# Attention in a four-layer kernel: all batches prepared in the lead, and scores in slots of one head pair

### What does this kernel compute?

```python
def _L1_attn_ref(x, wq, bq, wk, bk, wv, bv, wo, bo):   # 16 heads of 16, SCALE = 256 ** -0.5
    b, t, d = x.shape
    h, hd = (NUM_HEADS, HEAD_DIM)
    q = (x @ wq + bq).reshape(b, t, h, hd).transpose(0, 2, 1, 3)
    k = (x @ wk + bk).reshape(b, t, h, hd).transpose(0, 2, 1, 3)
    v = (x @ wv + bv).reshape(b, t, h, hd).transpose(0, 2, 1, 3)
    scores = jnp.einsum('bhqd,bhkd->bhqk', q, k) * SCALE
    probs = jax.nn.softmax(scores, axis=-1)
    attn = jnp.einsum('bhqk,bhkd->bhqd', probs, v)
    attn = attn.transpose(0, 2, 1, 3).reshape(b, t, d)
    return attn @ wo + bo

x = x + _layernorm(_L1_attn_ref(_layernorm(x, axis=-1), ...), axis=-1)
```

### What does the change do?

The two groups of batch 0 are prepared first, as before. The other six groups, 84 units, are spread among the leading double tiles of maxima, which are now 60; H is computed by VectorE instead of GpSimd, an F unit is 256 columns wide instead of 512, and V and the rows of Q and K in DRAM have room for all four batches. The loop goes by slots: one pair's scores, in every odd slot the four heads' values of the step two slots back, one double tile of maxima. Output units are spread over other slots, and the shift row of a quad is turned 25 slots ahead of its scores.

```diff
-QSTEPS = HALVES * AT
-BSTEPS = QUADS * QSTEPS
-STEPS = BATCH * BSTEPS
+QSLOTS = 2 * HALVES * AT
+BSLOTS = QUADS * QSLOTS
+SLOTS_ALL = BATCH * BSLOTS
+OSLOTS = 2 * AT
 MTILES = 2 * AT * HALVES
-MLEAD = MTILES + 8
-TAIL = 12
+MLEAD = MTILES + 28
+VLAG = 2
+TAIL = 24
+def group_units(b, g):
+    units = [("T", b, g, k) for k in range(KD)]
+    units += [("F", b, g, n, k, x) for n in range(2) for k in range(KD) for x in range(2)]
+    return units + [("V", b, g, c) for c in range(GT)]
+def ahead_units(w):
+    rest = [u for i in range(HALVES, BATCH * HALVES) for u in group_units(*divmod(i, HALVES))]
+    return rest[len(rest) * w // MLEAD:len(rest) * (w + 1) // MLEAD]
-def extra_units(s):
+def extra_units(p):
...
+    if b < BATCH:
+        if r in (118, 120, 122, 124):
+            found += [("AT", b, (r - 118) // 2)]
+        if r in (121, 123, 125, 127):
+            found += [("Y", b, (r - 121) // 2)]
+    if b:
+        if r in (8, 12, 16, 20):
+            found += [("AT", b - 1, GT + (r - 8) // 4)]
+        if r in (10, 14, 18, 22):
+            found += [("Y", b - 1, GT + (r - 10) // 4)]
...
@@ sync
-            for quad in range(QUADS):
-                fill_slice(0, quad)
-            place_shift(0)
-            for b in range(BATCH):
...
+            fill_slice(0, 0)
+            fill_slice(0, 1)
+            keep_qk(1, 0)
+            fill_slice(0, 2)
+            keep_qk(1, 1)
+            fill_slice(0, 3)
+            for b in range(2, BATCH):
+                keep_qk(b, 0)
+                keep_qk(b, 1)
+            for q in range(BATCH * QUADS):
+                place_shift(q)
+                b, quad = divmod(q - 1, QUADS)
+                if q and b + 1 < BATCH:
+                    fill_slice(b + 1, quad)
@@ vector
+            def normed_x(n_th):
+                v.wait_ge(x_rstd, n_th + 1)
+                if n_th:
+                    b, g = divmod(n_th - 1, HALVES)
+                    v.wait_ge(ring_full, seat["T", b, g, KD - 1] + 1)
+                for c in range(GT):
+                    V.tensor_scalar(H[:, c, :], X[:, n_th, c, :], MVX[:, n_th, c, 0:1],
+                                    RSTDX[:, n_th, c:c + 1], ALU.subtract, ALU.mult
+                                    ).then_inc(h_ready, 1)
...
             for w in range(MLEAD):
+                for name in ahead_units(w):
+                    after = batch_groups(name[1], name[2]) + 1
+                    if name[0] == "F" and name[3:] == (0, 0, 0) and after < GROUPS:
+                        moments_x(after)
+                    if name[0] == "F" and name[3:] == (1, 0, 0) and after < GROUPS:
+                        normed_x(after)
                 maxima(w)
@@ tensor
+            def with_values(step):
+                q, kt = step // (HALVES * AT), step % AT
+                b, quad = divmod(q, QUADS)
+                read("S", 2 * step + 1)
...
             for w in range(MLEAD):
                 maxima(w)
+                for name in ahead_units(w):
+                    unit(name)
             unit(("SH", 0))
-            for s in range(STEPS + TAIL):
-                if s < STEPS:
-                    for pair in range(2):
-                        scores(s, pair)
-                        w = MLEAD + 2 * s + pair
-                        if w < MTILES * BATCH * QUADS:
-                            maxima(w)
-                if 0 < s <= STEPS:
-                    with_values(s - 1)
-                for name in extra_units(s):
+            for p in range(SLOTS_ALL + TAIL):
+                if p < SLOTS_ALL:
+                    scores(p)
+                if p % 2 and VLAG <= p < SLOTS_ALL + VLAG:
+                    with_values((p - VLAG) // 2)
+                if p + MLEAD < MTILES * BATCH * QUADS:
+                    maxima(p + MLEAD)
+                for name in extra_units(p):
                     unit(name)
```

More of the change, by code:

```diff
@@ L1618 @@
 SROW = 3 * AH_DIM
-QSTEPS = HALVES * AT
-BSTEPS = QUADS * QSTEPS
-STEPS = BATCH * BSTEPS
+QSLOTS = 2 * HALVES * AT
+BSLOTS = QUADS * QSLOTS
+SLOTS_ALL = BATCH * BSLOTS
+OSLOTS = 2 * AT
 MTILES = 2 * AT * HALVES
-MLEAD = MTILES + 8
-TAIL = 12
-def extra_units(s):
+MLEAD = MTILES + 28
[9 more added lines that the diff above has]
+def extra_units(p):
     found = []
-    b, r = divmod(s, BSTEPS)
-    q, k = divmod(s + 4, QSTEPS)
+    b, r = divmod(p, BSLOTS)
+    q, k = divmod(p + 25, QSLOTS)
     if k == 0 and 0 < q < BATCH * QUADS:
         found += [("SH", q)]
[L1635 to L1652, removed]
+    n, k = divmod(p - VLAG - 1, OSLOTS)
+    if k == 0 and 0 < n <= BATCH * QUADS * HALVES:
+        found += [("OT", (n - 1) // HALVES, (n - 1) % HALVES)]
+    if b < BATCH:
[8 more added lines that the diff above has]
+            found += [("Y", b - 1, GT + (r - 10) // 4)]
     return found
@@ L1672, in attention_stage @@
         STAT = sb("STAT", [P, GT, 6])
-        MVX, MVU = (sb(n, [P, HALVES, GT, 2]) for n in ("MVX", "MVU"))
-        RSTDX, RSTDU = (sb(n, [P, HALVES, GT]) for n in ("RSTDX", "RSTDU"))
+        MVX = sb("MVX", [P, GROUPS, GT, 2])
+        MVU = sb("MVU", [P, HALVES, GT, 2])
+        RSTDX = sb("RSTDX", [P, GROUPS, GT])
+        RSTDU = sb("RSTDU", [P, HALVES, GT])
         VE = sb("VE", [P, GT])
@@ L1677, in attention_stage @@
         HT = sb("HT", [P, KD, GROUP])
-        F = [sb(f"F{n}", [P, KD, GROUP]) for n in range(2)]
+        FU = sb("FU", [P, 2, KD * GROUP])
+        F = [FU[:, n, :].rearrange("p (k x) -> p k x", k=KD) for n in range(2)]
+        U = FU[:, :, :].rearrange("p n (t d) -> p (n t) d", d=D)
         HI = [sb(f"HI{n}", [P, KD, GROUP], F32R) for n in range(2)]
@@ L1684, in attention_stage @@
         KS = sb("KS", [P, PAIRED, SEQ], F32R)
-        VS = [sb(f"VS{n}", [P, AT, AH_HEADS * VW]) for n in range(2)]
-        M2 = [sb(f"M2{n}", [P, 4, AT, HALVES]) for n in range(2)]
+        VS = [sb(f"VS{n}", [P, AT, AH_HEADS * VW]) for n in range(BATCH)]
+        M2 = [sb(f"M2{n}", [P, 2, 2, AT, HALVES]) for n in range(2)]
         MP = [sb(f"MP{n}", [P, 4 * AT]) for n in range(2)]
@@ L1732, in attention_stage @@
         for g in range(HALVES):
[L1733 to L1736, removed]
+            ring += group_units(0, g)
+        for w in range(MLEAD):
+            mring += [("M", w, e) for e in range(2)]
+            ring += ahead_units(w)
         ring += [("SH", 0)]
-        for s in range(STEPS + TAIL):
-            if s < STEPS:
-                ring += [("S", s, pair) for pair in range(2)]
-                mring += [("M", w, e) for w in range(MLEAD + 2 * s, MLEAD + 2 * s + 2)
-                          for e in range(2) if w < MTILES * BATCH * QUADS]
-            for name in extra_units(s):
+        for p in range(SLOTS_ALL + TAIL):
+            if p < SLOTS_ALL:
+                ring += [("S", p)]
+            if p + MLEAD < MTILES * BATCH * QUADS:
+                mring += [("M", p + MLEAD, e) for e in range(2)]
+            for name in extra_units(p):
                 (mring if name[0] == "OT" else ring).append(name)
@@ L1782, in fill_slice @@
                 if b:
-                    last = (b - 1) * BSTEPS + (quad + 1) * QSTEPS - 1
-                    sp.wait_ge(ring_read, seat["S", last, 1] + 1)
+                    last = (b - 1) * BSLOTS + (quad + 1) * QSLOTS - 1
+                    sp.wait_ge(ring_read, seat["S", last] + 1)
                 else:
@@ L1789, in fill_slice @@
                     for part_at, part in enumerate(parts):
-                        rows = qk_rows[b % 2, n, part, :, :].rearrange(
+                        rows = qk_rows[b, n, part, :, :].rearrange(
                             "(c e d) x -> e d c x", e=2, d=AH_DIM)
@@ L1799, in place_shift @@
                 sp.wait_ge(ring_read, seat["SH", q] + 1)
-                sp.dma_start(shift_rows[q % 2].rearrange("c e t x -> (c e t) x"),
+                quad = q % QUADS
+                sp.dma_start(shift_rows[q % 2].rearrange("e c t x -> (e c t) x"),
                              SHF[q % 2][:, :].bitcast(F32)).then_inc(sh_out, 16)
                 sp.wait_ge(sh_out, 16 * (q + 1))
-                quad = q % QUADS
+                if q >= 1:
+                    sp.wait_ge(sh_in, 32 * q)
                 for e in range(2):
@@ L1846, in inverse_std, with rstd_x @@
                 g_.wait_ge(done, n_th + 1)
[L1848 to L1857, removed]
+            def rstd_x(n_th):
+                inverse_std(MVX[:, n_th, :, :], RSTDX[:, n_th, :], n_th, x_stats, x_gps, x_rstd)
             def low_parts(b, g):
@@ L1873, in value_bias @@
                     g_.wait_ge(ring_read, seat["V", b, g, c] + 1)
-                    v = VS[b % 2][:, t, :]
+                    v = VS[b][:, t, :]
                     G.tensor_tensor(v, v, BV[:, :], ALU.add).then_inc(v_ready, 1)
@@ L1891, in add_x @@
                 G.tensor_tensor(x, x, U[:, g * GT:(g + 1) * GT, :], ALU.add).then_inc(x_done, 1)
[L1893 to L1896, removed]
-            for b in range(BATCH):
[L1898 to L1913, removed]
```

(148 more changed lines are left out.)

35 lines of the change are left out of this document (9 added, 26 removed).

### What does the profiler show before the change?

One profiled execution on the slowest core, in us unless ns is written; L12 is line 12 of the kernel. 1 busy time (PEld: TensorE's weight loads), 2 busy tenths in 40 slices (PEclk: granted clock), 3 DMA queues, 4 the chain that ended last, 5 costly groups with the idle time before them and its releaser, 6 DMA issues. The chain is left out here.

```text
span 3069.4 us, 37810 instructions
## 1 busy us (share of the span) xinstructions
PE 2481.5 (81%) x11576; PEld 1433.7 (47%) x11577; DVE 1491.4 (49%) x3179; ACT 1082.8 (35%) x1795; POOL 811.3 (26%) x1026
## 2 busy tenths in 40 slices
PE   8999999999688898048898889799997506999990
PEld 4666656666545777023333333333332503666650
DVE  4444444544531333728677578568781511222226
ACT  3333333333212121221666566566666101111112
POOL 2234323333352333140201310420202162222112
PEclk9999999999599999565999899899999557999995
DMA  8930000000220222325032031122100421111114
GB/s 214 174 4 0 0 0 0 0 0 0 74 76 34 85 87 88 111 86 70 29 70 42 28 70 26 23 75 39 22 1 1 167 84 61 45 45 46 45 45 165
DMA packets 136142, 171.30 MB, mean 56 GB/s; under 512 B 37976, under 2 KB 107960, under 8 KB 136056
## 3 DMA queue, kind: packets, MB, share of 16 engines
q1 hardware_dynamic: 123000, 134.48, 20.1%
q0 software_dynamic: 13056, 35.73, 3.3%
HBM read 92.24 MB, written 78.00 MB: 55 GB/s over the span
## 5 line engine op out<-in xcount | busy, mean ns | idle before, releaser
L1948 DVE TENSOR_REDUCE at_M<-at_MRING 128x1 f32<-128x512 f32 x1024 | 636.0, 682 | 282.7 <-PE at_MRING L2152 281.5
L2059 ACT ACTIVATE at_PB<-at_RING 128x1024 f32<-128x1024 f32 x512 | 495.7, 1022 | 155.8 <-PE at_RING L2165 152.5
L2152 PE MATMUL at_MRING<-at_KS,at_QS 48*128 48x512 f32 x1024 | 349.6, 458 | 81.7 <-DVE at_M L1948 59.0
L2181 PE MATMUL at_PO<-at_PB,at_VS 128*17 128x512 f32 x2048 | 275.6, 610 | 0.2
L2165 PE MATMUL at_RING<-at_QS,at_KS 49*128 49x512 f32 x1024 | 242.9, 471 | 25.5 <-ACT at_HI L2020 16.7
L2152 PEld LDWEIGHTS at_MRING<-at_KS,at_QS 48*128 48x128 f32 x1024 | 153.7, 198 | 214.3 <-DVE at_M L1948 179.8
L1319 ACT ACTIVATE ex_SG<-ex_PGA 128x176 f32<-128x176 f32 (+1 forms) x146 | 66.7, 457 | 527.7 <-PE ex_PGA L1369 527.7
L1342 DVE TENSOR_TENSOR ex_HH<-ex_SG,ex_PUP 128x176 f32<-128x176 f32 (+1 forms) x146 | 74.8, 512 | 364.7 <-PE ex_PUP L1369 364.7
L1369 PE MATMUL ex_PGA<-moe_WU,ex_XT 128*128 x584 | 203.3, 471 | 18.1 <-issue 10.5
L1409 PE MATMUL ex_PY<-moe_WD,ex_HT 128*128 (+1 forms) x864 | 211.2, 381 | 0.0
L2165 PEld LDWEIGHTS at_RING<-at_QS,at_KS 49*128 49x128 f32 x1024 | 98.6, 188 | 226.9 <-ACT at_PB L2059 115.7
(11 more groups left out here) (258 smaller groups left out, 3969.5 us busy)
## 6 DMA issues: line engine op xcount, KB each, us to landing
ex_XG<-routed_rows SPq DMA_DIRECT2D x160, 128.5 KB, 2.1
routed_rows<-mb_EMPTY SPq DMA_DIRECT2D x80, 256.0 KB, 8.7
cb_GY<-expert_rows SPq DMA_DIRECT2D x32, 512.0 KB, 5.0
at_QS<-qk_rows SPq DMA_DIRECT2D x96, 128.0 KB, 5.3
at_KS<-qk_rows SPq DMA_DIRECT2D x96, 128.0 KB, 8.5
qk_rows<-at_HI SPq DMA_DIRECT2D x16, 512.0 KB
qk_rows<-at_LO SPq DMA_DIRECT2D x16, 512.0 KB
moe_WU<-in_up SPq DMA_DIRECT2D x8, 1024.0 KB
```

Source lines behind the costliest of these rows:

```text
L1948: V.tensor_reduce(M2[q % 2][:, 2 * pair + e, qt, half:half + 1], MRING[u % NM][:, :], AX.X, ALU.max).then_inc(m_read, 1)
L2059: A.activation(PB[(s * 2 + pair) % PBUF][:, :], take("S", s, pair)[:, :], ACT.Exp, scale=SCALE).then_inc(ring_read, 1)
L2152: T.matmul(mput("M", w, e)[:, :], QS[rows, 2 * quad + pair, qt * P:(qt + 1) * P], KS[rows, 2 * quad + pair, half * GROUP:(half + 1) * GROU ...
L2181: ins = T.matmul(PO[32 * j:32 * j + VW, :], VS[b % 2][:, kt, head * VW:(head + 1) * VW], PB[(s * 2 + j // 2) % PBUF][:, j % 2 * GROUP:(j % ...
```

### How long did it take before?

| | |
|---|---|
| time | 3072.03 us, median of 3 (3070.3 to 3076.84) |
| profiled execution | 3071.34 us, span 3069.4 us |
| busy over the span | TensorE 2481.5 us (81%), VectorE 1491.4 (49%), ScalarE 1082.8 (35%), GpSimd 811.3 (26%) |
| transposes of prepared rows (L2099), 64 | 15.1 us of TensorE |
| maxima (L2152), 1024 | 349.6 us of TensorE, 0.68 for a double tile |
| scores (L2165), 1024 / values (L2181), 2048 | 242.9 / 275.6 us of TensorE |
| output units AT (L2133) and Y (L2140), four batches | 14.8 + 38.1 us of TensorE |
| exp (L2059), 512 | 1022 ns each on ScalarE |
| low parts of Q and K (L1866), 32 | 1277 ns each on GpSimd |
| granted TensorE clock, 1680 to 1700 us and 1940 to 1960 us | 0.50 and 0.74 |
| TensorE waits in 1437 to 2340 us | for reductions of maxima 58.6 us, for evictions of F 16.7, for H of GpSimd 10.7 |

### What was predicted before the run?

TensorE was taken to pace the attention loop. Scores would begin at 1551 us, 110 later; with a loop of 763 us the last fall near 2314, 40 earlier: 3072 - 40 = 3032 us, range 2992 to 3068.

### Did it help?

The kernel now needs 1.5% less time.

The changed kernel takes 3026.89 us (median of 4, 3023.24 to 3031.23) where the kernel before takes 3072.24: a ratio of 0.9849, interval 0.9837 to 0.9862. The profiled execution took 3023.24 us, its span is 3021.5.

The account below looks back on a forecast made before the run.

Parts of the forecast that it names:

- the lead takes 155 us and 10 for the round trip: Lead: units 89 us and 60 double tiles 41, with waits and a partly low clock 155, plus 10 for the shift's round trip.
- 1.43 us a slot: Loop: VectorE's 17.38 us in 20 as 28 reductions of 0.62, 1.43 us a slot; 452 slots take 646 us.
- the order inside a step keeps the gaps: Loop: the order inside a step keeps the gaps between maxima, so the clean pace of 1.43 us a slot holds.
- The strongest way to the other side: Lead stays at the low clock: 211 us in place of 155, time 3088 us; slower was given 0.08.

### Why was the prediction right, and which of its terms were off?

**The main cause is the place of the preparation.** The preparation of a batch is its normalised rows, their transposes and the projections to Q, K and V; the lead is the stretch from the first maxima to the first scores, the loop that from the first scores to the last. The prediction said that taking the preparation of batches 1 to 3 out of the loop and into the lead would gain about 40 us. The change gained 45, and most of it is this. In the kernel before, leaving that preparation out shortened the loop from 914.0 to 807.4 us: 106.6 us was its price there. In the changed kernel, leaving it out shortened the lead from 122.9 to 76.5 us: 46.4 is its price there. With the lead of 40 double tiles, the order of the loop and the places of outputs and shift rows put back, the ratio to the kernel before was 0.9834 (0.9811 to 0.9857), beside 0.9846 (0.9831 to 0.9860) for the whole change on the same chip.

**A quarter of the gain is something else.** Of the 47.9 us between the two profiled executions, the lead and the loop together give 37.3. The start gives 11.7, where the prediction had 1.6. From the layer's first statistics to its first maxima it takes 61.7 us instead of 72.9, and where batches 1 to 3 are not prepared at all 61.6 instead of 70.3. So this part does not come from the place: batch 0 is prepared faster. Rows are normalised by VectorE, at a median of 0.41 us, instead of GpSimd at 1.22, and the projections are in smaller pieces; the first fill of a slice is issued at 1362.8 us instead of 1373.7. Which of the two gives how much was not tried.

**What was not tried of the main cause.** No run keeps the preparation in the loop in its new form, so the two prices differ in form as well as in place. In the old loop TensorE waited 16.7 us for evictions of Q and K and 10.7 for rows from GpSimd. An estimate: had the new form saved all of these waits, 106.6 - 27.4 = 79 us would still be paid in the loop, against 46.4 in the lead.

**Why it is cheaper in the lead.** In the loop TensorE is the busiest engine (18.0 of 20 us, at the full clock), so each unit is paid, and where the preparation met the outputs of the last batch the engines waited for one another: 20 exps in 60 us instead of 34. In a lead of maxima alone VectorE has no time left (20.00 of 20 us), a double tile takes 1.2 us, and TensorE runs at 0.50, that is 1.2 GHz. With the units among the maxima TensorE is at 2.4 GHz (0.99 over 110 us), the unit behind a double tile starts 0.42 us after it, and VectorE is busy 89 of 110. So 88.5 us of units lengthen the lead by 46. How much of this is the clock and how much the time that VectorE leaves to TensorE, no run separates. The Trainium skill (Perfetto Trace Analysis, Optimization Strategy) says that a kernel whose most-contended engine changes over time may gain by interleaving those regimes; the two prices agree with it.

**The step "the lead takes 155 us and 10 for the round trip" was too long by 42 us.** Its 89 us for the units, the pieces of the preparation, were right (88.5). It put 60 double tiles at 0.68 us, 41 us; but of the 116.5 us from the first maxima to the wait for the first shift row, which the first scores need, the units leave 28, 0.47 a tile. The 0.68 is a busy time averaged over the run, and it is mostly the loop's: 0.64 us at nearly the full clock, where other matmuls lie among those of a tile and the times shown overlap, and 1.19 in the old lead at the low clock. Then it added 25 us for waits and a low clock; TensorE waited 0.8 us for other engines and its clock was 0.99. ScalarE did wait for the writes of Q and K, 8.9 us, but that did not reach TensorE. The round trip was a wait of 6.4 us, not 10.

**The step "1.43 us a slot" was too short, and the loop with it, by 44 us.** A slot is one pair's scores and one double tile of maxima, with values in every other slot. The prediction took VectorE's 17.38 us in a window of 20 for reductions alone, and divided by 0.62 us: 28 reductions. The 0.62 holds in the loop (four in 2.48 us). But 0.7 of the 17.38 us normalise an output; the 16.7 left are 27 reductions, 1.48 us a slot. Counted by exps, the kernel before makes a slot in 1.48 us (54 in 80 us) and the changed kernel in 1.50. Over 452 slots the 0.07 are 32 us. The first scores to the last maxima took 736.7 us; 452 slots at 1.50 and the 46 us put down for outputs leave 13 of them, which were not followed further.

**That the time came so close is luck.** It lay 5 us from the forecast because one term was 42 us too large and the other 44 too small; the start was 10 us earlier than forecast and the end 1 later.

**The step "the order inside a step keeps the gaps" held.** With values ahead of the maxima or behind them, a slot takes 1.48 to 1.50 us.

**The strongest way to the other side, a lead at the low clock, did not come.** The clock was 1.00 from 1400 to 1480 us. The same lead without the units did stay at 0.50 with TensorE busy 20.00 of 20 us. What the preparation takes at that clock, put at 142 us, no run shows. The Trainium skill (TensorE: Matmul & The Clock Gate, What's actually happening) has the throttled clock as the default that activity releases; here the maxima alone did not release it, and the maxima with projections did.

### What carries over to other kernels?

Price a piece of work at each place that it could have, by leaving it out there: 107 us in a loop where TensorE was the busiest engine, 46 us in a lead where VectorE had no time left. For a pace, measure from one step to the next, or count the events that mark a step (exps, stores) in a window of many steps; an engine's busy time in a short window holds other work too, here 0.7 of 17.4 us, and that made 1.43 of 1.50. A busy time averaged over a run is not what an instruction adds to another stretch: a double tile of the same maxima showed 1.19 us in the old lead and 0.64 in the loop, and put off what stood behind it by 0.42 in the new lead.

### What did the runs show of the hardware that was not expected?

The changed kernels scatter more than the kernel before. With the preparation in the lead and the order, the places and the lead of 40 tiles put back, six runs took 3012.32 to 3036.72 us, at mean clocks from 0.910 to 0.901, where the faster runs have the higher clock; eleven of the kernel before on the same chip took 3065.51 to 3077.17. The traces show where the low clock lies. After the same wait for the shift row (7.2 us), the windows of two kernels with the same lead differ. The first is the one with order and places put back, the second the changed kernel with a lead of 40 tiles:

```profile
1494.00:1534.00 40.00, 40.00 (x141) 14.71 (x139) 22.96 (x38) 19.20 (x21) 0.00 (x0) 0.50 0.00 0
```

```profile
1494.00:1534.00 40.00, 37.26 (x202) 13.53 (x198) 31.27 (x53) 26.65 (x27) 0.00 (x0) 0.86 0.00 1
```

With TensorE busy throughout, the clock stayed at 0.50 for all 40 us in one and came back in the other: 21 exps against 27. A second trace of the first kernel, on another chip, has the same:

```profile
1497.00:1537.00 40.00, 40.00 (x142) 14.75 (x138) 23.13 (x38) 19.22 (x21) 0.00 (x0) 0.50 0.00 0
```

Both its traces are of its slowest executions (3031.02 and 3036.72 us), so whether the order of the loop or the single execution decides here is open. Later in the loop it differs between executions of one kernel. A profiled execution of the changed kernel on that other chip has a span of 3036.8 us; 14 of its 15 us over the first chip's 3021.5 lie in the loop, in batch 2. Its windows there, and those of the first execution at the same place:

```profile
1980.00:2020.00 40.00, 39.90 (x162) 14.16 (x158) 24.21 (x43) 19.36 (x21) 6.31 (x5) 0.57 0.14 18
```

```profile
1966.00:2006.00 40.00, 35.72 (x201) 12.76 (x201) 32.98 (x63) 25.69 (x28) 8.42 (x7) 0.91 0.27 41
```

TensorE was busy 39.90 of 40 us at a mean clock of 0.57: at the low level the loop ran on, slower, without getting out of it for most of that stretch. Why one execution stays there and another does not is open.
